# The order of the stages' steps chosen anew on four engines, steps called up to two turns later

**Profile.** One profiled execution on the slowest core, in us unless ns is written; L12 is line 12 of the kernel. 1 busy time (PEld: TensorE's weight loads), 2 busy tenths in 40 slices (PEclk: granted clock), 3 DMA queues, 4 the chain that ended last, 5 costly groups with the idle time before them and its releaser, 6 DMA issues.

```text
span 1033.2 us, 33492 instructions
## 1 busy us (share of the span) xinstructions
PE 865.3 (84%) x12145; PEld 598.1 (58%) x12145; DVE 828.5 (80%) x2886; ACT 655.3 (63%) x1506; POOL 502.0 (49%) x902
## 2 busy tenths in 40 slices
PE   0577889999888888899989889989998888898654
PEld 0345556666666666666666666666666666665443
DVE  7346788898888888889888888888988888888642
ACT  0244676677767766667767766766777676765431
POOL 4112445455555554455555555545555555544431
PEclk9978999999999999999999999999999999999876
DMA  1000001100111101100011110111001110100000
GB/s 54 16 16 3 22 28 33 33 24 16 33 33 32 33 28 33 32 31 18 24 33 32 33 32 28 33 33 34 17 23 33 32 33 28 33 28 27 21 16 16
DMA packets 42916, 28.60 MB, mean 28 GB/s; under 512 B 3648, under 2 KB 42752, under 8 KB 42752
## 3 DMA queue, kind: packets, MB, share of 16 engines
q1 hardware_dynamic: 41808, 25.91, 8.2%
q10 hardware_dynamic: 944, 0.54, 0.2%
HBM read 9.66 MB, written 4.19 MB: 13 GB/s over the span
## 4 chain that ended last, share of the span: by engine, by line
PE 62%; ACT 14%; DVE 10%; issue 10%; POOL 2%; DMA 1%; SPq 1%; DVEq 0%; POOLq 0%; ACTq 0%
PE ps_s L1029 9%; PE ps_m L1029 9%; PE ps_g L1029 9%; PE ps_x L1029 7%; PE ps_u L1029 7%; PE ps_a L1029 7%; PE ps_pt L1107 6%; PE ps_x L1161 3%; ACT v_win L471 3%; ACT f_ht L471 3%; ACT k_st L548 2%; ACT f_hlift L501 2%; ACT a_xn L524 2%; PE ps_u L1154 1%; DVE f_bn L649 1%
## 5 line engine op out<-in xcount | busy, mean ns | idle before, releaser
L429 POOL TENSOR_TENSOR f_hq<-f_hr,h_short 128x352 f32<-128x352 f32 x128 | 100.7, 787 | 154.7 <-DVE f_hr L674 154.7
L421 POOL TENSOR_TENSOR f_hs<-f_h,h_inv 128x704 f32<-128x704 f32 x64 | 88.8, 1388 | 175.9 <-DVE h_inv L851 175.9
L1029 PE MATMUL ps_x<-wd_t,f_ht 128*128 128x128 f32 x768 | 120.4, 295 | 16.8 <-ACT f_ht L471 16.8
L1029 PEld LDWEIGHTS ps_x<-wd_t,f_ht 128*128 128x128 f32 x768 | 101.6, 197 | 45.9 <-ACT f_ht L471 26.0
L471 ACT ACTIVATE probs_t<-ps_pt 128x512 f32<-128x512 f32 x128 | 76.1, 595 | 63.1 <-PE ps_pt L1107 63.1
L1029 PE MATMUL ps_g<-wgu_t,f_xt 128*128 128x352 f32 x256 | 104.8, 491 | 2.3 <-ACT f_xt L471 0.5
L1029 PE MATMUL ps_u<-wgu_t,f_xt 128*128 128x352 f32 x256 | 98.9, 468 | 0.0
L496 ACT ACTIVATE probs<-ps_s 128x512 f32<-128x512 f32 x128 | 76.5, 598 | 27.3 <-PE ps_s L1029 25.7
L768 DVE TENSOR_REDUCE mx<-ps_s 128x8 f32<-128x512 f32 x128 | 84.5, 681 | 6.5 <-PE ps_s L1029 6.5
L1161 PE MATMUL ps_x<-ident,f_hq 128*128 128x128 f32 x384 | 69.1, 291 | 24.2 <-POOL f_hq L429 14.1
L471 ACT ACTIVATE f_ht<-ps_x 128x384 f32<-128x384 f32 x128 | 63.9, 499 | 34.2 <-PE ps_x L1161 31.4
(11 more groups left out here) (184 smaller groups left out, 2232.8 us busy)
## 6 DMA issues: line engine op xcount, KB each, us to landing
f_res<-y_in SPq DMA_DIRECT2D x64, 128.0 KB, 2.0
x_ln<-in_L_attn_a_x_dram SPq DMA_DIRECT2D x32, 128.0 KB, 2.3
x_res<-in_L_attn_a_x_dram SPq DMA_DIRECT2D x32, 128.0 KB, 2.8
b_res<-y_out SPq DMA_DIRECT2D x32, 128.0 KB, 2.2
out_dram<-y_out SPq DMA_DIRECT2D x32, 128.0 KB, 1.8
ffn_raw<-in_L_ffn_w_down_dram ACTq DMA_DIRECT2D x1, 176.0 KB, 6.3
ffn_raw<-in_L_ffn_w_gate_dram ACTq DMA_DIRECT2D x2, 64.0 KB, 4.7
ffn_raw<-in_L_ffn_w_up_dram ACTq DMA_DIRECT2D x2, 64.0 KB, 5.5
```

The source lines that it names most:

```text
L421: pool.tensor_tensor(f_hs[:, c].rearrange("p (b k) -> p b k", k=FP4_BLOCK), f_h[:, c].rearrange("p i (b k) -> p (i b) k", k=FP4_BLOCK), h_ ...
L429: pool.tensor_tensor(f_hq[:, c, i, 0:FF].rearrange("p (b k) -> p b k", k=FP4_BLOCK), f_hr[:, c, i * FF:i * FF + FF].rearrange("p (b k) -> ...
L1029: return pe.matmul(out, lhsT, rhs, start=start, stop=stop, skip_group_check=True)
```

**Timings so far.**

| what | value |
|---|---|
| time, median of 3 (range) | 1034.91 us (1034.66 to 1037.26) |
| the profiled execution: its own time, span | 1034.93 us, 1033.2 us |
| TensorE matmul busy | 865.3 us, 84% |
| VectorE busy | 828.5 us, 80% |
| ScalarE busy | 655.3 us, 63% |
| GpSimd busy | 502.0 us, 49% |
| chain that ended last, by engine | PE 62%, ACT 14%, DVE 10%, issue 10% |
| granted TensorE clock, mean | 0.969 |

**Reference program.**

```python
x = x + attn_a(layernorm(x))   # 16 heads of 8; q and k RMS-normed; a causal window of 32; biases
x = x + ffn(layernorm(x))      # width 352
x = x + attn_b(layernorm(x))   # one head of 128, causal, no output projection
x = x + ffn(layernorm(x))      # the same weights again

def fp4_quant_dequant(x):      # blocks of 16 along the last dimension
    scale = max(max(abs(xb)) / 6, 1e-12)
    return grid[searchsorted(mid, abs(xb / scale))] * sign(xb) * scale

def fp4_linear(x, w): return fp4_quant_dequant(x) @ fp4_quant_dequant(w).T
def ffn(x): return fp4_linear(silu(fp4_linear(x, w_gate)) * fp4_linear(x, w_up), w_down)
```

**Modification.** The operations, the buffers and the waits within each step stay. What changes is the order in which `turn` calls the steps on GpSimd, ScalarE, VectorE and TensorE, and the point at which a turn begins: most steps of ScalarE, VectorE and TensorE are now called one turn later than their lag says (`T1`), and those that ended the old turn, with those that were `T1` before, two turns later (`T2`). The pipeline takes 38 turns in place of 37. SyncE's order of transfers is unchanged.

```diff
--- before.py
+++ after.py
...
-    TURNS = SEQS + DEPTH - 1
+    TURNS = SEQS + DEPTH
...
@@ -441,22 +441,22 @@
                                    ).then_inc(done["qk_n"], 1)
             def turn(T):
-                T1 = T.later(1)
+                T1, T2 = T.later(1), T.later(2)
+                if T1.on(LAG_F[0]): h_scaled(T1, 0)
+                if T1.on(LAG_F[0]): h_quantised(T1, 0, 0)
                 if T1.on(LAG_F[0]): h_quantised(T1, 0, 1)
+                if T1.on(LAG_A1): qk_normed(T1)
+                if T1.on(LAG_F[1]): h_scaled(T1, 1)
+                if T.on(LAG_A1): a_rstd_nb(T)
                 if T.on(LAG_F[0]): f_rstd_nb(T, 0)
-                if T.on(LAG_A1): a_rstd_nb(T)
+                if T.on(LAG_F[1]): f_rstd_nb(T, 1)
                 if T.on(LAG_F[0]): x_scaled(T, 0)
-                if T.on(LAG_F[1]): f_rstd_nb(T, 1)
                 if T.on(LAG_F[0]): x_quantised(T, 0)
+                if T.on(LAG_F[1]): x_scaled(T, 1)
                 if T1.on(LAG_F[1]): h_quantised(T1, 1, 0)
-                if T.on(LAG_F[1]): x_scaled(T, 1)
                 if T.on(LAG_B): b_rstd_nb(T)
                 if T.on(LAG_F[1]): x_quantised(T, 1)
                 if T1.on(LAG_F[1]): h_quantised(T1, 1, 1)
-                if T.on(LAG_F[0]): h_scaled(T, 0)
-                if T.on(LAG_F[0]): h_quantised(T, 0, 0)
-                if T.on(LAG_A1): qk_normed(T)
-                if T.on(LAG_F[1]): h_scaled(T, 1)
             pool.wait_ge(setup_pool, 31)
             pool.wait_ge(setup_rows, N_ROWS)
...
@@ -598,43 +598,43 @@
-                T1 = T.later(1)
-                if T1.on(LAG_B): b_exp(T1)
-                if T1.on(LAG_A2): o_transposed(T1)
-                if T1.on(LAG_B): b_p_transposed(T1)
-                if T.on(LAG_A2): q_transposed(T)
-                if T.on(LAG_A2): k_stacked(T)
-                if T1.on(LAG_F[0]): h_t(T1, 0, 0)
-                if T1.on(LAG_F[1]): h_lift(T1, 1)
-                if T.on(LAG_F[0]): f_normed(T, 0)
-                if T1.on(LAG_A1): v_evac(T1)
-                if T.on(LAG_A1): a_normed(T)
-                if T.on(LAG_F[0]): x_lift(T, 0)
-                if T1.on(LAG_F[0]): h_t(T1, 0, 1)
-                if T.on(LAG_A1): a_x_transposed(T)
-                if T.on(LAG_F[1]): f_normed(T, 1)
-                if T.on(LAG_F[0]): x_t(T, 0)
...
+                T1, T2 = T.later(1), T.later(2)
+                if T2.on(LAG_F[0]): h_lift(T2, 0)
+                if T2.on(LAG_A2): exp(T2, 1, 0)
+                if T2.on(LAG_B): b_tv_evac(T2)
+                if T2.on(LAG_F[1]): tanh(T2, 1, 1)
+                if T2.on(LAG_A2): exp(T2, 1, 1)
+                if T2.on(LAG_A2): probs_t_evac(T2, 1, 0)
+                if T2.on(LAG_A2): probs_t_evac(T2, 1, 1)
+                if T2.on(LAG_B): b_exp(T2)
+                if T2.on(LAG_B): b_p_transposed(T2)
+                if T1.on(LAG_A2): q_transposed(T1)
+                if T2.on(LAG_F[0]): h_t(T2, 0, 0)
+                if T2.on(LAG_A2): o_transposed(T2)
+                if T1.on(LAG_A2): k_stacked(T1)
+                if T2.on(LAG_F[1]): h_lift(T2, 1)
+                if T1.on(LAG_A1): a_normed(T1)
+                if T2.on(LAG_A1): v_evac(T2)
+                if T1.on(LAG_F[0]): f_normed(T1, 0)
+                if T1.on(LAG_A1): a_x_transposed(T1)
+                if T1.on(LAG_F[1]): f_normed(T1, 1)
+                if T1.on(LAG_F[0]): x_lift(T1, 0)
+                if T2.on(LAG_F[0]): h_t(T2, 0, 1)
+                if T1.on(LAG_A2): exp(T1, 0, 0)
...
+                if T1.on(LAG_A2): probs_t_evac(T1, 0, 1)
+                if T2.on(LAG_F[1]): h_t(T2, 1, 1)
+                if T1.on(LAG_F[1]): tanh(T1, 1, 0)
...
@@ -948,77 +948,77 @@
-                T1 = T.later(1)
-                if T1.on(LAG_F[1]): h_inverse(T1, 1)
-                if T1.on(LAG_A2): a_residual(T1)
-                if T.on(LAG_F[0]): f_stats(T, 0)
-                if T1.on(LAG_B): b_residual(T1)
-                if T.on(LAG_A1): a_stats(T)
-                if T1.on(LAG_F[1]): h_up(T1, 1)
-                if T.on(LAG_F[0]): x_max(T, 0)
-                if T.on(LAG_F[0]): x_scales(T, 0)
-                if T.on(LAG_F[0]): x_inverse(T, 0)
-                if T1.on(LAG_F[0]): f_residual(T1, 0, 0)
-                if T.on(LAG_F[1]): f_stats(T, 1)
-                if T.on(LAG_F[0]): x_up(T, 0)
-                if T.on(LAG_A2): smax(T, 0, 0)
-                if T.on(LAG_F[0]): x_round(T, 0)
-                if T.on(LAG_A2): smax_part1(T, 0, 0)
-                if T.on(LAG_A2): smax(T, 0, 1)
-                if T.on(LAG_A2): smax_part2(T, 0, 0)
-                if T1.on(LAG_F[1]): h_round(T1, 1)
-                if T.on(LAG_F[1]): x_max(T, 1)
-                if T.on(LAG_A1): qk_clip(T)
-                if T.on(LAG_F[1]): x_scales(T, 1)
-                if T1.on(LAG_F[0]): f_residual(T1, 0, 1)
-                if T.on(LAG_F[1]): x_inverse(T, 1)
-                if T.on(LAG_B): b_stats(T)
-                if T.on(LAG_F[0]): gate(T, 0, 0)
-                if T.on(LAG_F[0]): h(T, 0, 0)
-                if T.on(LAG_A2): smax_part1(T, 0, 1)
-                if T.on(LAG_A2): smax_part2(T, 0, 1)
-                if T.on(LAG_F[1]): x_up(T, 1)
...
-                if T1.on(LAG_F[1]): f_residual(T1, 1, 1)
-                if T.on(LAG_A1): newton_y(T, 2)
-                if T.on(LAG_F[1]): h_max(T, 1)
-                if T.on(LAG_A2): o_sums(T)
-                if T.on(LAG_A2): o_normed(T)
-                if T.on(LAG_F[1]): h_scales(T, 1)
-                if T.on(LAG_A2): o_bad_found(T)
-                if T.on(LAG_A2): o_guarded(T)
-                if T.on(LAG_B): b_sums(T)
+                T1, T2 = T.later(1), T.later(2)
+                if T2.on(LAG_F[1]): gate(T2, 1, 1)
+                if T2.on(LAG_B): b_max(T2)
+                if T2.on(LAG_F[1]): h(T2, 1, 1)
+                if T2.on(LAG_B): b_max_scaled(T2)
+                if T2.on(LAG_A1): newton_y(T2, 2)
+                if T2.on(LAG_F[1]): h_max(T2, 1)
+                if T2.on(LAG_A2): o_sums(T2)
+                if T2.on(LAG_A2): o_normed(T2)
+                if T2.on(LAG_A2): o_bad_found(T2)
+                if T2.on(LAG_F[1]): h_scales(T2, 1)
+                if T2.on(LAG_A2): o_guarded(T2)
+                if T2.on(LAG_F[1]): h_inverse(T2, 1)
+                if T2.on(LAG_B): b_sums(T2)
+                if T1.on(LAG_A1): a_stats(T1)
+                if T2.on(LAG_B): b_residual(T2)
+                if T2.on(LAG_A2): a_residual(T2)
+                if T1.on(LAG_F[0]): f_stats(T1, 0)
+                if T2.on(LAG_F[1]): h_up(T2, 1)
+                if T1.on(LAG_F[1]): f_stats(T1, 1)
+                if T1.on(LAG_A2): smax(T1, 0, 0)
+                if T2.on(LAG_F[0]): f_residual(T2, 0, 0)
+                if T1.on(LAG_F[0]): x_max(T1, 0)
+                if T1.on(LAG_A2): smax_part1(T1, 0, 0)
+                if T1.on(LAG_F[0]): x_scales(T1, 0)
+                if T1.on(LAG_A2): smax_part2(T1, 0, 0)
+                if T1.on(LAG_F[0]): x_inverse(T1, 0)
+                if T1.on(LAG_A2): smax(T1, 0, 1)
+                if T1.on(LAG_F[1]): x_max(T1, 1)
+                if T1.on(LAG_A2): smax_part1(T1, 0, 1)
+                if T1.on(LAG_F[1]): x_scales(T1, 1)
+                if T1.on(LAG_A2): smax_part2(T1, 0, 1)
+                if T1.on(LAG_F[0]): x_up(T1, 0)
+                if T1.on(LAG_F[0]): x_round(T1, 0)
+                if T1.on(LAG_A1): qk_clip(T1)
+                if T1.on(LAG_F[1]): x_inverse(T1, 1)
+                if T2.on(LAG_F[1]): h_round(T2, 1)
+                if T2.on(LAG_F[0]): f_residual(T2, 0, 1)
+                if T1.on(LAG_A1): ms_sum(T1)
+                if T1.on(LAG_B): b_stats(T1)
+                if T1.on(LAG_A1): ms_eps(T1)
+                if T1.on(LAG_F[0]): gate(T1, 0, 0)
+                if T1.on(LAG_F[0]): h(T1, 0, 0)
+                if T1.on(LAG_A1): seed(T1)
+                if T1.on(LAG_F[1]): x_up(T1, 1)
+                if T1.on(LAG_A1): newton_a(T1, 0)
...
+                if T1.on(LAG_F[0]): h_up(T1, 0)
+                if T1.on(LAG_A1): newton_a(T1, 2)
+                if T1.on(LAG_F[0]): h_round(T1, 0)
+                if T1.on(LAG_A1): newton_b(T1, 2)
+                if T2.on(LAG_F[1]): f_residual(T2, 1, 1)
...
@@ -1248,52 +1248,52 @@
-                T1 = T.later(1)
-                if T1.on(LAG_A2): values(T1, 1, 1)
-                if T.on(LAG_A2): qk_transpose(T)
-                if T1.on(LAG_A2): o_transpose(T1)
-                if T1.on(LAG_F[0]): h_transpose(T1, 0, 0)
-                if T1.on(LAG_B): b_p_transpose(T1)
-                if T1.on(LAG_A2): a_project(T1)
-                if T1.on(LAG_B): b_values(T1)
-                if T1.on(LAG_A1): v(T1)
-                if T.on(LAG_A2): scores(T, 0, 0)
-                if T1.on(LAG_F[0]): down(T1, 0, 0)
-                if T.on(LAG_A2): scores(T, 0, 1)
-                if T1.on(LAG_F[0]): h_transpose(T1, 0, 1)
-                if T.on(LAG_A1): a_x_transpose(T)
-                if T1.on(LAG_F[0]): down(T1, 0, 1)
```

(122 more changed lines are left out.)

**Effect.** New time over old: 0.9694, so faster.

The changed kernel takes 1002.5 us, the median of four runs (1000.97 to 1007.46), against 1034.79 us: a ratio of 0.9694, 95% interval 0.9658 to 0.9729. Its profiled execution took 1007.46 us, the slowest of the four, with a span of 1005.7 us.

A forecast was written before the change was run, and what follows sets the result against it. TensorE was taken as the limit for 18.7 us of a 28.5 us turn, with VectorE close behind. Gains of 0.7 + 0.8 + 0.4 less 0.9 give 1.0 us a turn, 34 us over some 34 turns: 1000 us, range 968 to 1034.

The forecast's parts named there:

- 0.7 us at the transpose of `o_n`: TensorE's wait for VectorE's `o_n`: `b_p_transpose` and `h_transpose(0, 0)` now cover it too, 0.7 us a turn off.
- 0.8 us ahead of `v`: TensorE's wait for `y3`: `b_values` and `b_residual` go first, `a_project` fills the gap, 0.8 us a turn off.
- 0.4 us on ScalarE: ScalarE does `q_t` and `h_t(0, 0)` while it used to wait for `o_t`; later evacuations start sooner, 0.4 us gained.
- 0.9 us for a new stall at `shift(0, 1)`: TensorE stalls some 0.9 us a turn, as the maxima come on VectorE behind `smax(0, 1)` and `x_max(1)`.
- only TensorE's idle time can be won: Around the old turn boundary TensorE loses about 2.7 us a turn, and only that can be won.

The follow-up runs named there:

- the boundary alone: Kernel before with the transposes covering `o_n`'s wait, `b_values` ahead of `a_project`, and `b_residual` ahead of `a_residual` and the statistics: 1101.21 us, ratio 1.0608.

**Why the time came out at 1002.5 us.**

The forecast was 1000 us, from four terms a turn: 0.7 us at the transpose of `o_n` (attention A's output), 0.8 us ahead of `v` (attention A's value projection), 0.4 us on ScalarE, less 0.9 us for a new stall at `shift(0, 1)`, 1.0 us net. The kernel went from 1034.79 to 1002.5 us, 1.0 us a turn on average. The net is right, but partly by luck: two of the four terms did not come, they are of nearly equal size and opposite sign, and a third can't be checked.

**The main cause** is that the transposes of `b_p` (attention B's probabilities) and of the first FFN's `f_hq` now run while VectorE prepares `o_n`. TensorE's wait for `o_n` fell from 21.5 to 6.0 us over 21 turns, 0.7 us a turn as forecast, and the way from the transpose of `o_n` to `v` from 3.67 to 2.92 us. With these two transposes put back behind the transpose of `o_n`, and ScalarE's evacuations with them, the changed kernel took 1034.45 us, at 0.9972 of the kernel before: without that cover the new order gains nothing in time. But the cover is not the whole of it. The median turn was 28.7 us before, 27.5 in the changed kernel and 28.1 with the cover undone, so it brings about 0.6 of the 1.2 us. The other half was still there with the cover undone; that kernel lost it again in four turns of 30.5 to 33.3 us, at the lower clock or with TensorE at a stop, and in a longer start and drain. In it TensorE also waited 0.6 us a turn for the evacuation of `b_p`'s transpose, as in neither of the other two, so 0.6 us may be too much for the cover.

The cover does not pay by itself. Put into the old order alone it made the kernel slower, 1056.07 us: there `y3` (attention B's result, which has to leave its PSUM bank before `v`) stood behind `a_residual` and the statistics on VectorE, so TensorE reached its wait ahead of `v` sooner and stood there longer, and the way to `v` stayed at 3.68 us. From `v` on to `qk` it took 6.24 us in place of 5.50; in its timeline a GpSimd operation of 0.79 us in place of 0.20 holds ScalarE up there, which no run isolates. In the new order `y3` no longer stands behind those two.

**The step that failed first: 0.8 us off the wait ahead of `v`.** The prediction had `b_residual`, which makes `y3`, run as soon as `b_values` is through. The wait did not fall: 22.2 us over 21 turns before, 24.7 after, 1.2 us a turn. In the new order `a_stats` stands ahead of `b_residual`, and VectorE waits there for `x_ln`, 1.1 us a turn, a transfer that the prediction never looked at. SyncE's queue was unchanged by the diff, but it issues `x_ln` fifth in a row behind the store, and what VectorE asks of it came earlier. With `load_residual` and `b_keep` moved ahead of that store, and nothing else, the kernel took 985.3 us and a median turn 26.5 us in place of 27.5, the wait ahead of `v` was 0.2 us and VectorE's wait for `x_ln` was 0.4 us in all; the same move in the old order brought half a per cent (a ratio of 0.9952). So the term was there to be had, and SyncE's order held it back.

**The step that failed second: a stall of 0.9 us at `shift(0, 1)`.** It was at most 0.2 us, and it stayed away when the wait ahead of `v` was gone too. The prediction counted VectorE's way through `smax(0, 1)` and `x_max(1)`, but not what TensorE does meanwhile: `a_x_transpose`, `h_transpose(0, 1)` and `qk` fill the time.

**The 0.4 us on ScalarE** can't be told apart. The wait of `down(0, 1)` for `f_ht`, 8.0 us over 21 turns, is gone, but new ones for `y_out` and `b_p` take 9.9 us.

**A third step failed: that only TensorE's idle time can be won.** Between the two spans, 1033.2 and 1005.7 us, lie 27.5 us. TensorE's idle time went from 167.9 to 152.8 us, which is 15.1 of them; the other 12.4 are its busy time, from 865.3 to 852.9 us with the same 12145 matmuls. A part of that is the values of attention A, now in one batch: 28.2 us for 21 turns in place of 34.3. The batch is as short with the cover undone (27.1 us for 20 turns), so it belongs to the half of the gain that the cover does not bring. The ends of matmuls are modelled in the profile, so the split is rough, and no run isolates the batch.

**What no run took apart** is the rest of the new order. Moving the cover and `y3` alone, in the old order, took 1101.21 us, though the way from `o_n`'s transpose to `v` became as short (2.82 us): `b_residual` then waited 1.8 us a turn for `b_res`, and the first FFN's chain behind it came late. And putting `b_residual` ahead of `a_stats` in the new order took 1025.21 us. So the gain needs more of the new order than these moves; which of the others, is open.

**What to carry to other kernels.**

In a pipeline of in-order queues, a wait that is covered pays only if the next wait of that engine does not hang on the same chain: follow the chain to the next wait before adding up. Look at the queues that a reordering leaves alone, SyncE's above all: a step called earlier may find its transfer still behind a store that waits for the end of the turn. And try a reordering as a whole: here three sensible parts of it, or corrections to it, cost 20 to 66 us against the kernel that they were put into.

**What the runs showed of the hardware.**

A GpSimd subtraction, sum or product on two elements a partition (`nm`, `ve` and `nb` of the layer norms) takes 0.20 us as a rule. When it starts while VectorE's `h_up`, which reads two tensors from SBUF, is under way, it ends 0.05 us after `h_up` does: 0.75 us for most of the `f_nm` that are hit in the changed kernel, 0.90 for `a_ve` before. The order of the steps decides who is hit: `a_ve` in 21 of 32 turns before, 26 of the 64 `f_nm` in the changed kernel, but `a_nb` (median 669 ns), which is on the way to TensorE, with `b_residual` ahead of `a_stats`. The Trainium skill, "SBUF — State Buffer", section "Who interferes with whom", says that a VectorE instruction with two SBUF inputs contends with a GpSimd instruction that reads SBUF, and that the order of issue decides who blocks. The trace agrees: in the kernel with the cover alone, `h_up` starts at 565.83 us and ends at 566.69, and `f_nb`, which starts at 565.95, ends at 566.74.

The granted clock, 1.00 in the steady part of the kernel before (200 to 800 us), fell three times there in the changed kernel: it is 0.66 from 224 to 229 us and from 726 to 731, and the longest fall is this one (busy time by engine, then the granted clock, DMA share and GB/s):

```profile
335.00:340.00 5.00, 2.97 (x23) 2.55 (x23) 2.82 (x14) 3.95 (x11) 1.72 (x3) 1.00 0.25 74
340.00:345.00 5.00, 4.33 (x82) 2.69 (x82) 2.84 (x14) 3.02 (x6) 4.08 (x12) 0.58 0.01 2
345.00:350.00 5.00, 4.95 (x24) 3.78 (x17) 3.78 (x14) 1.94 (x5) 0.62 (x1) 0.50 0.01 3
```

Each time TensorE had just stood still for about 2 us in one piece: 1.96 us from 338.6, ahead of `v`, and 2.07 and 2.10 us from 222.3 and 724.1, within the batch of values, where the profile shows nothing that it waited for. After the stop at 338.6 it ran at the lower of its two levels, 1.2 GHz, for most of 10 us, and that turn took 32.4 us against a median of 27.5. With the boundary alone in the old order the clock is 0.95 from 200 to 800 us, and one turn of the kernel with the cover alone, too, took 33.7 us, with the lower clock in it; how much of these kernels' 66 and 20 us is the clock, no run tells.
